# First graph of a four-layer graph network: normalisation as one batch, its adjacency in three DMAs, bias rows on partitions 0, 32 and 64

## What was changed

The loads: x came as two DMAs (tiles 0 to 15, tiles 16 to 63) and comes as three (0 to 7, 8 to 15, 16 to 63). The first graph's adjacency (4 MB) came as one DMA and comes as three (row of blocks 0, then 1 to 3, then 4 to 7), the five weights of the stage between the first and the second; tiles 8 to 15 of x are issued behind the last of them. The first graph's eight tiles are normalised ahead of the pipeline: all statistics, one GpSimd power for the eight, all normalisations; steps 0 to 7 of the pipeline skip them. The three bias parts are made in place on partitions 0, 32 and 64 of a 96-partition tile that is zero elsewhere, in six operations where eleven stood, half of them after the statistics; the load of them grows from 9 KB to 288 KB.

```diff
+BIAS_ROWS = 96
-        rows = sb("rows", [3, H0 + 2 * D], BF16)
+        rows = sb("rows", [BIAS_ROWS, H0 + 2 * D], BF16)
...
-        CONST_ROWS = [(sel3[:], "c_sel3"), (rows_f[:, 0, :], "rows")]
+        CONST_ROWS = [(rows_f, "rows")]
...
-            half = 2 * TB
-            sp.dma_start(x[:, 0:half, :], in_ap["x"][:, 0:half, :]).then_inc(s_x0, 16)
+            sp.dma_start(x[:, 0:TB, :], in_ap["x"][:, 0:TB, :]).then_inc(s_x0, 16)
...
-            load(0, 0, True)
+            sp.dma_start(adjT[:, 0, 0], in_ap["adjT"][0, :, 0]).then_inc(s_adj_first[0], 16)
             for dst, name in CONST:
                 sp.dma_start(dst, in_ap[name]).then_inc(s_const, 16)
+            sp.dma_start(adjT[:, 0, 1:4], in_ap["adjT"][0, :, 1:4]).then_inc(s_adj_first[1], 16)
+            sp.dma_start(adjT[:, 0, 4:TB], in_ap["adjT"][0, :, 4:TB]).then_inc(s_adj[0], 16)
+            sp.dma_start(x[:, TB:2 * TB, :], in_ap["x"][:, TB:2 * TB, :]).then_inc(s_x1, 16)
             load(1, 1, True)
-            sp.dma_start(x[:, half:T, :], in_ap["x"][:, half:T, :]).then_inc(s_x1, 16)
+            sp.dma_start(x[:, 2 * TB:T, :], in_ap["x"][:, 2 * TB:T, :]).then_inc(s_x2, 16)
...
-            bf = rows[:]
-            src, a, b, c = (rows_f[:, k, :] for k in range(4))
-            bias_link(V.tensor_scalar(src[:, 0:H0], src[:, 0:H0], WSCALE, None, ALU.mult))
-            bias_link(V.tensor_copy(bf, src))
-            bias_link(V.tensor_copy(a, bf))
-            bias_link(V.tensor_tensor(b, src, a, ALU.subtract))
-            bias_link(V.tensor_scalar(c, a, sel3[0:3, 0:1], None, ALU.mult))
-            bias_link(V.tensor_copy(bf, b))
-            bias_link(V.tensor_copy(a, bf))
-            bias_link(V.tensor_tensor(b, b, a, ALU.subtract))
-            bias_link(V.scalar_tensor_tensor(c, a, sel3[0:3, 1:2], c, ALU.mult, ALU.add))
-            bias_link(V.scalar_tensor_tensor(c, b, sel3[0:3, 2:3], c, ALU.mult, ALU.add))
-            bias_link(V.tensor_copy(bf, c))
+            bias_link(V.tensor_scalar(rows_f[:, 0:H0], rows_f[:, 0:H0], WSCALE, None, ALU.mult))
+            bias_link(V.tensor_copy(rows[:], rows_f))
+            bias_link(V.tensor_tensor(rows_rest, rows_f, rows[:], ALU.subtract))
+
+            def rest_of_bias():
+
+                bias_link(V.tensor_copy(rows_mid, rows_rest))
+                V.tensor_copy(rows[32:33], rows_mid[32:33])
+                bias_link(V.tensor_tensor(rows[64:65], rows_rest[64:65], rows_mid[64:65], ALU.subtract))
+
+            def first_graph():
+
+                dve.wait_ge(s_x0, 16)
+                for i in range(TB):
+                    V.bn_stats(bn0[:, i], row(x, i)).then_inc(s_vc, 1)
+                dve.wait_ge(s_vc, TB)
+                settled(dve, s_passed_v)
+                for i in range(TB):
+                    V.bn_aggr(mv0[:, i], bn0[:, i]).then_inc(s_stats, 1)
+                rest_of_bias()
+                dve.wait_ge(s_rstd, TB)
+                for i in range(TB):
+                    V.tensor_scalar(xn[:, i, 0:D], row(x, i), mv0[:, i, 0:1], rs0[:, i:i + 1],
+                                    ALU.subtract, ALU.mult).then_inc(s_norm, 1)
+            first_graph()
...
-                if t := tile(0):
-                    dve.wait_ge(s_x0 if t.n < 2 * TB else s_x1, 16)
+                if (t := tile(0)) and t.n >= TB:
+                    dve.wait_ge(s_x1 if t.n < 2 * TB else s_x2, 16)
                     V.bn_stats(bnA[:, t.s % 2], row(x, t.n)).then_inc(s_vc, 1)
...
-                if t := tile(1):
+                if (t := tile(1)) and t.n >= TB:
...
             pool.wait_ge(s_bias, 1)
+            pool.wait_ge(s_stats, TB)
+            G.tensor_scalar(mv0[:, :, 1], mv0[:, :, 1], LN_EPS, None, ALU.add).then_inc(s_pc, 1)
+            pool.wait_ge(s_pc, 1)
+            G.tensor_tensor(rs0, mv0[:, :, 1], mhalf[:, 0:TB], ALU.pow).then_inc(s_rstd, TB)
...
-                    pe.wait_ge(s_adj[p], t.g * 8 + 16 - 8 * p)
+                    if t.n < 4:
+                        pe.wait_ge(s_adj_first[min(t.n, 1)], 16)
+                    else:
+                        pe.wait_ge(s_adj[p], t.g * 8 + 16 - 8 * p)
...
-                    M.matmul(bank, ones[0:3, :], rows[:, 0:H0], start=False, stop=True).then_inc(s_h, 1)
+                    M.matmul(bank, ones[0:BIAS_ROWS, :], rows[:, 0:H0], start=False, stop=True).then_inc(s_h, 1)
...
+    arrays["rows"][::32] = np.concatenate([f("L0_gnn_b1"), f("L0_gnn_b2"), f("L1_ffn_bo")])
```

More of the change, by code:

```diff
@@ L131, in build @@
         mhalf = sb("mhalf", [P, T])
-        sel3 = sb("sel3", [P, 3])
         w1_f = sb("w1_f", [P, H0])
@@ L202, in build @@
         s_x1 = sem("s_x1")
+        s_x2 = sem("s_x2")
+        s_adj_first = [sem(f"s_adj_first{k}") for k in range(2)]
         s_bias = sem("s_bias")
@@ L326, in build @@
         zhl = wa([RINGS, RT, 2 * D], F16)
-        rows_f = carver()([4, H0 + 2 * D])[0:3]
+        wr0 = carver()
+        rows_f = wr0([H0 + 2 * D])[0:BIAS_ROWS]
+        rows_rest = wr0([H0 + 2 * D])[0:BIAS_ROWS]
+        rows_mid = wr0([H0 + 2 * D], BF16)[0:BIAS_ROWS]
         XN_AT = (RINGS + 2) * RT * D
@@ L338, in build @@
         mvA = wa([4, 2])
+        bn0 = wa([TB, 6])
+        mv0 = wa([TB, 2])
+        rs0 = wa([TB])
         bnA = wa([2, 6])
@@ L1204, in emit_d_pe @@
                     M.matmul(o, hD[L1][:, t.s % 2, k * P:(k + 1) * P], wo[:, k], start=(k == 0), stop=False)
-                M.matmul(o, ones[0:3, :], rows[:, H0 + D:H0 + 2 * D], start=False, stop=True).then_inc(d_o, 1)
+                M.matmul(o, ones[0:BIAS_ROWS, :], rows[:, H0 + D:H0 + 2 * D], start=False, stop=True).then_inc(d_o, 1)
         def stage_d_pe(pe):
@@ L1387, in pool_count @@
                 if lag == 11:
-                    return t.n + 1 + min(t.n + 11, T)
-                return t.n + 1 + max(0, t.n - 11 + 1)
+                    return t.n + 1 + min(t.n + 11, T) - TB + 1
+                return t.n - TB + 2 + max(0, t.n - 11 + 1)
             lagged(emit, T, LAG_A)
@@ L1409, in emit @@
                     p, i = t.s // TB, t.s % TB
+                    if t.n == 0:
+                        for first in s_adj_first:
+                            act.wait_ge(first, 16)
                     act.wait_ge(s_adj[p], t.g * 8 + 16 - 8 * p)
@@ L1443, in emit @@
                         pe.wait_ge(s_const, 16 * len(CONST))
-                        pe.wait_ge(s_bias, 11)
+                        pe.wait_ge(s_bias, 5)
                         pe.wait_ge(s_w1, 3)
@@ L1480, in emit @@
                                  start=(c == 0), stop=False)
-                    M.matmul(ps[:, 6, 0:D], ones[0:3, :], rows[:, H0:H0 + D], start=False, stop=True).then_inc(s_y, 1)
+                    M.matmul(ps[:, 6, 0:D], ones[0:BIAS_ROWS, :], rows[:, H0:H0 + D], start=False, stop=True).then_inc(s_y, 1)
                 if is_tile(tile(17), 0):
@@ L1510 @@
         "c_iotat": np.arange(NTS[0], dtype=np.float32).reshape(1, NTS[0]),
-        "c_sel3": np.eye(P, 3, dtype=np.float32),
         "w1": f("L0_gnn_W1"),
@@ L1515 @@
         "epsx": rep(f("L0_gnn_epsilon")),
-        "rows": rep(np.concatenate([f("L0_gnn_b1"), f("L0_gnn_b2"), f("L1_ffn_bo")]), 3),
+        "rows": np.zeros((BIAS_ROWS, H0 + 2 * D), np.float32),
     }
+    arrays["rows"][::32] = np.concatenate([f("L0_gnn_b1"), f("L0_gnn_b2"), f("L1_ffn_bo")])
     arrays |= {
```

## The computation

```python
def _L0_gnn_ref(x, adjacency, epsilon, W1, b1, rms_weight, W2, b2):
    neighbor_sum = jnp.einsum('bnm,bmd->bnd', adjacency, x)     # (8, 1024, 128)
    agg = epsilon * x + neighbor_sum
    h = jnp.einsum('bnd,dh->bnh', agg, W1) + b1                 # 512 wide
    h = jax.nn.silu(_rmsnorm(h, rms_weight))
    return jnp.einsum('bnh,hd->bnd', h, W2) + b2
...
x = x + _L0_gnn_ref(_layernorm(x, axis=-1), adj, ...)
x = x + _L0_ffn_ref(_layernorm(x, axis=-1), ...)     # 8 experts, top 2
x = x + _L1_gnn_ref(_layernorm(x, axis=-1), adj, ...)
x = x + _L1_ffn_ref(_layernorm(x, axis=-1), ...)     # its output bias bo is the third bias row
```

## Baseline

| | |
|---|---|
| median of 3 runs | 946.77 us (943.19 to 947.68) |
| the profiled execution's own time | 944.93 us |
| its span | 943.1 us |
| busy: PE / weight load / DVE / ACT / POOL | 90% / 78% / 68% / 61% / 52% of the span |
| granted TensorE clock, mean | 0.963 |

### One profiled run, no edit

The page is one execution under the profiler, slowest core; times in us unless marked ns, Lnnn a source line. Parts: engine busy times, 40 slices in busy tenths (PEclk is TensorE's granted clock), DMA queues, the critical chain, the costliest instruction groups (busy, mean ns, idle before and its releaser), DMA issues.

```text
span 943.1 us, 24522 instructions
## 1 busy us (share of the span) xinstructions
PE 852.9 (90%) x7496; PEld 732.4 (78%) x7496; DVE 641.2 (68%) x2225; ACT 574.7 (61%) x1304; POOL 487.6 (52%) x710
## 2 busy tenths in 40 slices
PE   1999998999999987899599788888889899999997
PEld 1777876778778765677477588888889799999997
DVE  7557888777887776787377945555562766666663
ACT  1746775766777655566367515555556766666664
POOL 3324787887887565692006677777740422222220
PEclk9979999999999997999799998999989899999999
DMA  8640614235051235778778589867866001010001
GB/s 355 268 180 1 269 46 183 98 136 207 26 219 32 79 113 167 206 236 247 227 211 235 154 306 297 245 206 221 242 182 204 25 2 46 2 46 2 30 19 46
DMA packets 90027, 141.86 MB, mean 150 GB/s; under 512 B 9896, under 2 KB 72872, under 8 KB 87851
## 3 DMA queue, kind: packets, MB, share of 16 engines
q1 hardware_dynamic: 81706, 123.50, 38.9%
q0 software_dynamic: 8192, 16.79, 6.2%
HBM read 104.87 MB, written 29.36 MB: 142 GB/s over the span
## 4 chain that ended last, share of the span: by engine, by line
PE 67%; POOL 11%; DVE 10%; issue 7%; ACT 2%; DMA 2%; SPq 1%; DVEq 0%; ACTq 0%; POOLq 0%
PE ps L1194 12%; PE ps L1457 11%; POOL work L933 9%; PE ps L1479 5%; PE ps L776 5%; PE ps L792 5%; PE ps L1467 4%; PE ps L1473 3%; PE ps L1182 3%; PE ps L1204 3%; PE ps L1065 3%; PE ps L764 2%; PE ps L1468 2%; PE ps L1177 2%; POOL work L919 1%
## 5 line engine op out<-in xcount | busy, mean ns | idle before, releaser
L533 POOL DMA_INDIRECT expert_rows<-work x128 | 134.9, 1054 | 46.7 <-issue 29.6
L933 POOL DMA_INDIRECT work<-expert_out,work x128 | 132.9, 1038 | 43.7 <-issue 37.0
L1457 PE MATMUL ps<-work,adjT 128*128 128x129 f32 x1024 | 131.6, 282 | 20.0 <-DVE work L1328 20.0
L1457 PEld LDWEIGHTS ps<-work,adjT 128*128 128x128 f32 x1024 | 122.6, 195 | 19.9 <-issue 19.9
L1119 DVE TENSOR_TENSOR work<-adjT,ws 128x512 f32<-128x512 f32 x128 | 88.4, 692 | 61.5 <-PE ps L1194 60.9
L1065 PE MATMUL ps<-work,adjT 128*128 128x128 f32 x1024 | 129.9, 282 | 0.0
L1194 PE MATMUL ps<-work 128*128 128x128 f32 x1024 | 126.7, 277 | 0.0
L1065 PEld LDWEIGHTS ps<-work,adjT 128*128 128x128 f32 x1024 | 124.9, 199 | 0.0
L1194 PEld LDWEIGHTS ps<-work 128*128 128x128 f32 x1024 | 121.2, 194 | 0.1
L1166 ACT ACTIVATE work<-ps,btab 128x128 f32<-128x128 f32 x256 | 80.1, 363 | 44.7 <-PE ps L1194 42.0
L1143 POOL TENSOR_SCALAR work<-work 128x1 f32<-128x1 f32 x64 | 15.2, 238 | 159.1 <-DVE work L1124 116.2
(11 more groups left out here) (191 smaller groups left out, 1814.5 us busy)
## 6 DMA issues: line engine op xcount, KB each, us to landing
adjT<-in_adjT SPq DMA_DIRECT2D x8, 4096.0 KB, 14.1
adjT<-in_adjT SPq DMA_DIRECT2D x64, 512.0 KB
adjT<-expert_rows SPq DMA_DIRECT2D x46, 256.0 KB
expert_out<-work SPq DMA_DIRECT2D x46, 256.0 KB, 3.5
adjT<-in_wr SPq DMA_DIRECT2D x16, 512.0 KB, 3.6
work<-ew SPq DMA_DIRECT2D x46, 128.0 KB
expert_rows<-work SPq DMA_DIRECT2D x18, 256.0 KB, 2.3
out<-x SPq DMA_DIRECT2D x4, 1024.0 KB, 3.9
```

Source lines behind the costliest of these rows:

```text
L533: G.indirect_dma_start(xs_rows, bass.IndirectOffsetOnAxis(slot[:, ring, k, i:i + 1], 0), zhl[:, ring, i, :], None).then_inc(r_scat[phase(t ...
L933: G.indirect_dma_start(yg[:, par, i, k, :], None, y_rows[q], bass.IndirectOffsetOnAxis(places[:, par, i, k:k + 1], 0)).then_inc(c_gath[par ...
L1457: mm = M.matmul(ps[:, t.s % 2, 0:D + 1], adjT[:, p, i, m * P:(m + 1) * P], xn[:, p * TB + m, :], start=(m == 0), stop=(m == TB - 1))
```

## On the chip

Change in run time: -2.8%.

| | before | after |
|---|---|---|
| median of 6 runs each | 944.6 us | 917.92 us (915.52 to 921.6) |
| ratio, 95% interval | | 0.9716 (0.969 to 0.9743) |
| the profiled execution's own time, its span | 944.93, 943.1 us | 920.08, 918.2 us |

A forecast was written before the change was run, and what follows sets the result against it. The prediction saw the change acting on the first 25 us, a chain of waits through VectorE. A second aggregation 0.8 us later, plus 1.6 us if slow, gave 0.8 to 2.4 us later: 948.2 us, between 943.5 and 951.5.

The forecast's parts named there:

- The wider bias matmuls have the same columns and I count nothing for them: Bias matmuls on TensorE: 96 partitions instead of 3 leave the columns the same, so no time was counted for them.
- The first aggregation, the adjacency matmuls of tile 0, can begin near 13.5 us: Start: with bias split cut and eight tiles batched, the first aggregation begins near 13.5 us instead of 19.95, 6.5 us sooner.
- Little of that arrives, since VectorE waits for tiles 8 to 15 of x, which are queued behind the adjacency: Start: VectorE's step 8 waits for x until about 20.4 us; second aggregation begins at 25.7 us, 0.8 us later.
- TensorE stands idle in between, and if its next work is slow again 1.6 us are lost: After the first aggregation: TensorE idles some 8 us; a second aggregation as slow as the first loses 1.6 us more.
- The forecast for the start as a whole: First 25 us: the sum is 0.8 to 2.4 us later, and everything behind it moves along.
- The shorter bias split: VectorE at the start: cut bias split and batched normalisation together were to bring the first aggregation 6.5 us sooner.

## Review

### Why the prediction was wrong

The prediction was 948.2 us, slightly slower, with 943.5 to 951.5 as its range; the kernel took 917.92 us, ratio 0.9716 (0.969 to 0.9743). The main cause of the measured outcome is the bias matmul over 96 partitions in place of 3. Over 3 it costs 0.25 us more in the last layer (the work on one tile went from 3.10 us to 2.85), and two of them cost 0.45 us more in each tile of the first stage, which is the first layer with the routing of the second (a plain step went from 4.66 us to 4.21). With the bias part alone put into the kernel before, it took 912.31 us (ratio 0.9664, 0.962 to 0.9708); with everything else changed and the matmuls back on 3 partitions, which leaves out the second and third part of each bias, it took 947.82 us (ratio 1.0039, 1.0013 to 1.0065).

1. **"The wider bias matmuls have the same columns and I count nothing for them": wrong, and the whole miss.** The duration does go by the columns: it is 0.22 us for 128 columns and 0.38 us for 512, over 3 rows as over 96. But the cost sat beside the instruction. In the last layer the matmuls with the output weights wo start 0.54 us ahead of the 3-row bias matmul and 0.44 us ahead of the 96-row one; the next transpose follows after 0.16 us and after 0.06 us. The weight load of the 3-row matmul starts with its own matmul, the 96-row load 0.11 us ahead, hidden under the neighbour. The limit is sharp: with 64 partitions the kernel took 946.7 us (one run), with 65 it took 918.25 us (one run). I had the trace of before with 128 of these matmuls in the first stage and 64 in the last layer, and read their durations without laying the start times side by side.

   The Trainium skill, in "TensorEngine Tiling (Array Packing)", section Available Configurations, lists arrangements of the array with all 128 rows in one tile and others with tiles of 64 or of 32 rows. In the section Key Properties of the same page the Trainium skill says that "Changing tiling mode (not just tile) drains the TensorE". The step between 64 and 65 partitions and the 0.1 us lost on either side of the matmul agree with that; that the mode was what changed is an inference, as the trace has no field for it, and what happens in the array at 64 rows stays open. The Trainium skill says in "TensorE: Matmul & The Clock Gate", section LDWEIGHTS (loading the stationary operand), that a weight load's time goes by columns and not by rows. The trace agrees for the load by itself, 0.09 us for 3 rows and 0.10 us for 96; its start time is what differed.

2. **Where the gain went in the first stage.** Had every tile gained its 0.45 us, it would be 28.8 us; the stage ended 8.3 us sooner. About 1.2 us went at the start, where the new order of loads made the first tiles later. Most of the rest went into a wait that had been small: in one step of four TensorE waits 1.3 us for a bank that VectorE empties only after the routing of four tiles, and that routing waits for a power (the reciprocal root) from GpSimd, which is busy with scatters. That step went from 4.79 us to 5.68, while the three others gained their 0.45 us. TensorE's waits of this kind grew from 7.1 to 22.4 us between 60 and 345 us. GpSimd's part is shown: with two of its small operations per tile taken away that step went from 5.68 to 4.92 us and the kernel took 912.65 us (ratio to before 0.9642, 0.96 to 0.9684). The part left over stands behind VectorE's own routing work, which is read from the trace and not tested. Some 4 us of the stage's loss are not attributed. With the bias part alone the stage ended 15.6 us sooner, 3.2 of them from its start. The last layer has no such wait, TensorE is its limit, and all of 64 x 0.25 = 16 us arrived.

3. **The first aggregation, the adjacency matmuls of tile 0, can begin near 13.5 us: right.** It began at 13.09 us, against 19.95.

4. **Little of that arrives, since VectorE waits for tiles 8 to 15 of x, which are queued behind the adjacency: right.** They landed at 19.7 us (20.4 was forecast), after a wait of 6.8 us, and the second aggregation began at 24.86 us, against 24.84 before (25.7 was forecast). With that one DMA issued ahead of most of the adjacency it began at 18.1 us and the kernel took 911.44 us (ratio to before 0.9643, 0.9606 to 0.968).

5. **TensorE stands idle in between, and if its next work is slow again 1.6 us are lost: right.** It paused 7.6 us, and the aggregation took 3.55 us against 1.89. In the kernel with the bias part alone the pause was 1.1 us and the aggregation took 1.89. The forecast for the start as a whole was 0.8 to 2.4 us later, and with everything but the bias matmuls changed the first tile was done 1.22 us later. The shares were others: the 0.8 us of a later second aggregation did not come, and the 1.6 us of its slowness did. Over its whole length that kernel was some 3.7 us slower by the ratio (1.2 to 6.1), so 2.4 us are neither shown nor excluded.

6. **The shorter bias split was counted only together with the new normalisation and loads.** Six operations instead of eleven freed VectorE 2.9 us sooner. With the tile-by-tile normalisation and the loads of before, 2.6 us of that reach the second aggregation (22.2 us against 24.8); with the new ones VectorE waits for x anyway. So the batch normalisation and its order of loads together cost time: TensorE is done with the first tile 4.3 us later in the changed kernel than with the bias part alone (40.05 us against 35.73). The order of the loads is what costs: with tiles 8 to 15 of x issued earlier, and the batch kept, that point is at 33.87 us.

### What to carry to other kernels

When a matmul contracts over 64 partitions or fewer (3 and 64 were tried here) between others over 128, lay the start times of its neighbours side by side and count the gap ahead of it and behind it; here it was 0.2 to 0.25 us per matmul, and a contraction over 65 or 96 partitions, most of them zeros, removed it. Then ask of each stage which engine has slack: the same saving per tile arrived whole where TensorE was the limit, and by less than a third where GpSimd and VectorE were close behind. When loads are split to start an engine sooner, order them by what the second piece of work waits for, not the first.

### What the runs showed of the hardware that was not expected

- The extra cost of a bias matmul is a step in the number of partitions: 3 and 64 give steps of 3.10 us in the last layer, 65 and 96 give 2.85. Its duration in the trace (0.22 to 0.23 us) shows nothing of it.
- A slow TensorE was not always in the clock's record. The first aggregation took 3.78 us and the second, after the pause of 7.6 us, 3.75 us in the timeline, where later ones take 2.00, and the granted clock stands at 1.00, the level of 2.4 GHz, over both; here the durations tell it, not the record:

```profile
13.00:17.00 4.00, 3.78 (x16) 3.51 (x16) 0.00 (x0) 0.00 (x0) 0.00 (x0) 1.00 1.00 430
17.00:24.40 7.40, 0.00 (x0) 0.00 (x0) 3.67 (x14) 2.43 (x3) 1.66 (x4) 1.00 1.02 438
24.40:28.40 4.00, 3.91 (x19) 3.83 (x20) 0.56 (x3) 1.42 (x3) 0.79 (x2) 1.00 1.02 442
```

These are stretches of the changed kernel: from and to, length, busy time of PE, PEld, DVE, ACT and POOL with counts, granted clock, DMA share and GB/s.
- GpSimd's power over 128x8 elements took 1.68 us, where eight of 128x1 would take 0.57 us each, 4.6 us in all: one over the eight tiles takes 2.9 us less.
